# Repeating the keys' reciprocal deviations by transfers instead of by matmuls

### Which function is being tuned?

```python
def _ln(t, w, b):
    m = jnp.mean(t, axis=-1, keepdims=True)
    v = jnp.var(t, axis=-1, keepdims=True)
    return (t - m) * jax.lax.rsqrt(v + EPS) * w + b

k_dca = _ln(kv_dca[:, :, 0], kn_dca_w, kn_dca_b)      # the last 16 keys
k = _ln(kv[..., :HD], kn_w, kn_b)                     # the other 1484 keys
v = kv[..., HD:]
ctx = _attn(qT, k.transpose(0, 2, 1, 3), v.transpose(0, 2, 1, 3))
ctx_dca = _attn(qT, k_dca.transpose(0, 2, 1, 3), v_dca.transpose(0, 2, 1, 3))
ctx = ctx + DCA_WEIGHT * ctx_dca
```

### What was edited?

The units R and their table are gone. The synchronizing engine writes r of a batch to DRAM and reads it back repeated 15 times for a pair of heads, into `r_wide`, and keys are multiplied from SBUF: heads 0 to 7 (g = 0) on VectorE, heads 8 to 15 (g = 1) on GpSimd. Two heads of a pair now take turns in the rows of a quadrant, so that one transfer with the repeats as outermost dimension fills 30 partitions. The first two partitions of each quadrant stay 1. Keys get two buffers, and four of their six units move to the end of the iteration before; an iteration -3 is added. The values are packed 17 columns to a head instead of 32.

```diff
 class Ring:
-    FIRST = -2
-    AHEAD = {KEYS: 2, SCORES: 1, CONTEXT: 0}
+    FIRST = -3
+    AHEAD = {EARLY: 3, KEYS: 2, SCORES: 1, CONTEXT: 0}
 class WideRing(Ring):
-    ORDER = [("S0", SCORES), ("R01", SCORES), ("S1", SCORES), ("R10", SCORES), ("S2", SCORES), ("T1", CONTEXT),
-             ("S3", SCORES), ("R11", SCORES), ("S4", SCORES), ("S5", SCORES), ("S6", SCORES), ("S7", SCORES), ("T0", SCORES),
-             ("S8", SCORES), ("var", KEYS), ("S9", SCORES), ("S10", SCORES), ("S11", SCORES), ("R00", KEYS)]
+    ORDER = [("S0", SCORES), ("S1", SCORES), ("S2", SCORES), ("T1", CONTEXT), ("S3", SCORES), ("var", KEYS), ("S4", SCORES),
+             ("S5", SCORES), ("S6", SCORES), ("S7", SCORES), ("T0", SCORES), ("S8", SCORES), ("S9", SCORES), ("S10", SCORES),
+             ("S11", SCORES)]
 class KeyRing(Ring):
-    ORDER = [("V0", SCORES), ("K00", KEYS), ("K01", KEYS), ("K02", KEYS), ("K10", KEYS), ("K11", KEYS), ("K12", KEYS),
-             ("V1", SCORES), ("V2", SCORES), ("V3", SCORES), ("V4", SCORES), ("V5", SCORES)]
+    ORDER = [("K11", KEYS), ("K12", KEYS), ("V0", SCORES), ("V1", SCORES), ("V2", SCORES), ("V3", SCORES),
+             ("V4", SCORES), ("V5", SCORES), ("K00", EARLY), ("K01", EARLY), ("K02", EARLY), ("K10", EARLY)]
...
         def _(sp):
-            for b in range(1, B):
-                sp.wait_ge(y_turned, b)
-                sh.load_y(sp, a, b)
+            def spread_r(n):
+                sp.wait_ge(newton, 2 * n.b + 2)
+                if n.b > 0:
+                    for g in range(G):
+                        sp.wait_ge(r_loaded[g], 64 * n.b)
+                for c in range(4):
+                    w = VC if c < 3 else VC + DCA
+                    sp.dma_start(r_rows[:, c * VC:c * VC + w], r[32 * c:32 * c + H, 0:w]).then_inc(r_written, 16)
+                sp.wait_ge(r_written, 64 * (n.b + 1))
+                for g in range(G):
+                    if n.b > 0:
+                        sp.wait_ge(k_ready[g], 2 * n.b)
+                    for j in range(4):
+                        rows = r_rows[8 * g + 2 * j:8 * g + 2 * j + 2].unsqueeze(0).broadcast_to([15, 2, SK])
+                        sp.dma_start(r_wide[g][32 * j + 2:32 * j + 32], rows).then_inc(r_loaded[g], 16)
+            for b in range(-3, B - 2):
+                if b + 4 < B:
+                    sp.wait_ge(y_turned, b + 4)
+                    sh.load_y(sp, a, b + 4)
+                if b >= -2:
+                    spread_r(At(b + 2))
...
-            def unit_r(it, n, g, h):
-                ps, full = put_wide(it, f"R{g}{h}")
-                pe.wait_ge(newton, 2 * n.b + 2)
-                for c in (2 * h, 2 * h + 1):
-                    w = VC + DCA if c == 3 else VC
-                    m = pe.matmul(ps[:, c % 2, 0:w], spread[32 * c:32 * c + 32, g, :], r_neg[32 * c:32 * c + 32, 0:w],
-                                  start=True, stop=True)
-                m.then_inc(full, 1)
...
                     if i == 0:
                         pe.wait_ge(q_ready, 2 * n.b + 2)
-                    if i % 2 == 0 and c < 2:
-                        sl, used = D_RING.place(it.plus(-1 if i == 0 else 0), f"R{g}{c}")
-                        pe.wait_ge(wide_free[sl], used + 1)
+                    if i % 6 in (0, 2):
+                        pe.wait_ge(k_ready[g], 2 * n.b + 1 + c)
...
+            def iteration(it, early=True, keys=True, scores=True, context=True, before=True):
+                cur, old = it.plus(1), it.plus(-1)
+                for i in range(12):
+                    unit_es(it, i, scores, context)
+                    if i == 2 and context:
+                        unit_t(it, it, 1)
+                    if i == 7 and scores:
+                        unit_t(it, cur, 0)
+                    if i > 0 and context:
+                        pv(it, i - 1)
+                    if i == 0 and before:
+                        pv(old, 11)
+                    if i < 2 and keys:
+                        unit_k(it, 1, i + 1)
+                    if 2 <= i < 8 and scores:
+                        unit_v(it, i - 2)
+                    if i == 3 and keys:
+                        unit_var(it)
+                    if i >= 8 and early:
+                        unit_k(it, (i - 8) // 3, (i - 8) % 3)
+            for b in range(-3, B):
+                iteration(At(b), early=b < B - 3, keys=-2 <= b < B - 2, scores=-1 <= b < B - 1, context=b >= 0, before=b >= 1)
...
         def _(pool):
+            def normalise(n, g):
+                pool.wait_ge(r_loaded[g], 64 * (n.b + 1))
+                if n.b > 1:
+                    pool.wait_ge(score_full, 12 * (n.b - 2) + 6 * g + 6)
+                pool.tensor_tensor(kT[n.par][g][:, 0:BANK], kc[n.par][:, g, 0:BANK], r_wide[g][:, 0:BANK], ALU.mult).then_inc(k_ready[g], 1)
+                pool.tensor_tensor(kT[n.par][g][:, BANK:MAIN], kc[n.par][:, g, BANK:MAIN], r_wide[g][:, BANK:MAIN], ALU.mult)
+                pool.tensor_tensor(k_dca[n.par][g][:, DROW:DROW + DCA], kc[n.par][:, g, DCOL:KW], r_wide[g][:, MAIN:SK], ALU.mult).then_inc(k_ready[g], 1)
...
+                if keys:
+                    squares(it, 1, 1)
                 if before:
                     divide(old, 1)
+                if keys:
+                    squares(it, 1, 2)
+                if scores:
+                    normalise(cur, 1)
...
         def _(dve):
-            def normalise(it, n, g, h):
-                ps, free = take(it, f"R{g}{h}")
...
+            def normalise(n, g):
...
                 if scores:
                     maxima(it, 4)
                     maxima(it, 5)
+                if keys:
+                    newton_step(new)
+                if scores:
                     maxima(it, 6)
...
                 if scores:
+                    maxima(it, 9)
                     maxima(it, 10)
                 if keys:
-                    newton_step(new)
+                    normalise(new, 0)
                 if scores:
                     maxima(it, 11)
-                if keys:
-                    normalise(it, new, 0, 0)
```

More of the change, by code:

```diff
@@ L37 @@
 KB = KP // 32
+HV = HD + 1
+VW = H * HV + 16
 KB_MAIN = MAIN // 32
@@ L54, in tables @@
     rot, const = np.zeros((128, 128)), np.zeros((128, 128))
-    var_sel, spread = np.zeros((128, G, 32)), np.zeros((128, G, 128))
+    var_sel = np.zeros((128, G, 32))
     own = np.zeros((128, 2))
     for h in range(8):
-        r = 32 * (h // 2) + 2 + 15 * (h % 2)
         one = 32 * (h // 2) + h % 2
-        rot[h * HD:(h + 1) * HD, r:r + 15] = z
+        r = slice(one + 2, 32 * (h // 2 + 1), 2)
+        rot[h * HD:(h + 1) * HD, r] = z
         const[h * HD:(h + 1) * HD, one] = 1.0
-        own[r:r + 15, h % 2] = own[one, h % 2] = 1.0
+        own[r, h % 2] = own[one, h % 2] = 1.0
         for g in range(G):
[L64 to L68, removed]
+            var_sel[r, g, 8 * g + h] = 1.0 / HD
     p = np.arange(128)
@@ L71, in tables @@
     parts = dict(
-        rot=rot, const=const, ones_row=(p[:, None] % 32 < 2), var_sel=var_sel, spread=spread, own=own,
+        rot=rot, const=const, ones_row=(p[:, None] % 32 < 2), var_sel=var_sel, own=own,
         query=np.stack([p < S1, (p >= S1) & (p < PR)], 1), blocks=blocks, dims=p[:, None] % HD == np.arange(HD))
@@ L88, in plus @@
         return At(self.b + k)
-KEYS, SCORES, CONTEXT = range(3)
+EARLY, KEYS, SCORES, CONTEXT = range(4)
 class Ring:
-    FIRST = -2
-    AHEAD = {KEYS: 2, SCORES: 1, CONTEXT: 0}
+    FIRST = -3
+    AHEAD = {EARLY: 3, KEYS: 2, SCORES: 1, CONTEXT: 0}
     def __init__(self, slots):
@@ L157, in __init__ @@
         self.y = sb("y", [128, KB, 32])
-        self.kc = sb("kc", [128, G, KP])
-        self.v_dca = [sb(f"v_dca{i}", [128, H, 2 * HD]) for i in range(2)]
+        self.kc = [sb(f"kc{i}", [128, G, KP]) for i in range(2)]
+        self.v_dca = [sb(f"v_dca{i}", [128, VW]) for i in range(2)]
         self.m_rows = [sb(f"m_rows{g}", [128, 2, 128]) for g in range(G)]
@@ L268, in _ @@
             pool.memset(sh.y[:, KB_MAIN:KB, :], 0.0).then_inc(zeroed, 1)
-            pool.memset(sh.kc[:, :, MAIN:DCOL], 0.0)
-            pool.memset(sh.kc[:, :, KW:KP], 0.0)
             for i in range(2):
+                pool.memset(sh.kc[i][:, :, MAIN:DCOL], 0.0)
+                pool.memset(sh.kc[i][:, :, KW:KP], 0.0)
                 pool.memset(sh.v_dca[i][:], 0.0)
@@ L449, in attention @@
         var_sel = sh.part("var_sel").rearrange("p (g c) -> p g c", g=G)
-        spread = sh.part("spread").rearrange("p (g r) -> p g r", g=G)
         yT = [sb(f"yT{i}", [128, KP]) for i in range(3)]
@@ L454, in attention @@
         k_dca = [[sb(f"k_dca{i}{g}", [128, 128]) for g in range(G)] for i in range(2)]
-        v = [sb(f"v{i}", [128, KT, H, 2 * HD]) for i in range(2)]
+        v = [sb(f"v{i}", [128, KT, VW]) for i in range(2)]
         q_cur = [sb(f"q_cur{i}", [128, 2 * G, PR]) for i in range(2)]
@@ L463, in attention @@
         newt = sb("newt", [128, VC + DCA])
-        r_neg = sb("r_neg", [128, VC + DCA])
```

(172 more changed lines are left out.)

### Where does the old version spend its time?

The page is one execution under the profiler, slowest core; times in us unless marked ns, Lnnn a source line. Parts: engine busy times, 40 slices in busy tenths (PEclk is TensorE's granted clock), DMA queues, the critical chain, the costliest instruction groups (busy, mean ns, idle before and its releaser), DMA issues. The chain is left out here.

```text
span 1626.5 us, 65863 instructions
## 1 busy us (share of the span) xinstructions
PE 1462.1 (90%) x30511; PEld 958.7 (59%) x30511; DVE 897.4 (55%) x1379; ACT 714.3 (44%) x1046; POOL 357.7 (22%) x565
## 2 busy tenths in 40 slices
PE   2558999999999999999999999999999844999858
PEld 2412666666666666666666666666666734456417
DVE  4335666666666666666666666666666235312312
ACT  2212555555555555555555555555555411110103
POOL 0012223323222233322223333222231021000000
PEclk9767999999999999999999999999999965999959
DMA  4021111121111111111111121111100084000181
GB/s 99 0 38 20 22 22 23 27 36 23 22 23 22 22 23 32 31 22 23 22 22 22 23 35 28 22 22 23 22 4 3 3 223 102 0 1 4 31 184 46
DMA packets 234737, 55.85 MB, mean 34 GB/s; under 512 B 204320, under 2 KB 233824, under 8 KB 234464
## 3 DMA queue, kind: packets, MB, share of 16 engines
q1 hardware_dynamic: 234464, 51.64, 16.3%
HBM read 49.78 MB, written 1.84 MB: 32 GB/s over the span
## 5 line engine op out<-in xcount | busy, mean ns | idle before, releaser
L766 ACT ACTIVATE a_pt<-score 128x896 f32<-128x896 f32 x384 | 352.7, 918 | 252.0 <-PE score L598 180.3
L920 DVE TENSOR_REDUCE a_m_part<-wide 112x2 f32<-112x1024 f32 x256 | 313.8, 1226 | 252.6 <-PE wide L579 252.6
L598 PE MATMUL score<-a_q_max,a_kT 32*128 32x112 f32 x6144 | 441.5, 282 | 4.3 <-ACT a_pt L766 4.1
L579 PE MATMUL wide<-a_kT,a_q_cur 32*112 32x512 f32 (+1 forms) x1536 | 419.8, 622 | 12.6 <-DVE a_kT L907 9.8
L598 PEld LDWEIGHTS score<-a_q_max,a_kT 32*128 32x128 f32 x6144 | 373.3, 186 | 6.4 <-ACT a_pt L766 6.4
L843 POOL TENSOR_TENSOR a_sq<-kc 128x512 f32<-128x512 f32 x192 | 198.4, 1040 | 187.6 <-ACT kc L781 98.4
L655 PE MATMUL acc<-a_pt,a_v 128*32 128x56 f32 x12288 | 231.9, 216 | 0.0
L655 PEld LDWEIGHTS acc<-a_pt,a_v 128*32 128x32 f32 x12288 | 174.7, 110 | 95.9 <-issue 65.9
L579 PEld LDWEIGHTS wide<-a_kT,a_q_cur 32*112 32x112 f32 x1536 | 106.4, 171 | 190.2 <-issue 121.3
L533 PE MATMUL key<-a_yT,wk 128*32 128x512 f32 (+1 forms) x1536 | 201.4, 597 | 14.9 <-ACT kc L781 8.5
L546 PE MATMUL key<-wv,a_yT 128*32 128x256 f32 x3008 | 201.7, 381 | 0.0
(11 more groups left out here) (226 smaller groups left out, 1549.9 us busy)
## 6 DMA issues: line engine op xcount, KB each, us to landing
y<-in_ctx_dram SPq DMA_DIRECT2D x128, 184.0 KB
w_up<-in_Wg_dram SPq DMA_DIRECT2D x16, 352.0 KB
w_up<-in_Wu_dram SPq DMA_DIRECT2D x16, 352.0 KB
w_down<-in_Wd_dram SPq DMA_DIRECT2D x16, 352.0 KB
y<-in_ctx_dram SPq DMA_DIRECT2D x128, 1.5 KB
y<-in_ctx_dram SPq DMA_DIRECT2D x128, 2.0 KB
q_x<-in_x_dram SPq DMA_DIRECT2D x1, 1792.0 KB, 8.0
x_tokens<-in_x_dram SPq DMA_DIRECT2D x1, 1792.0 KB, 7.8
```

Source lines behind the costliest of these rows:

```text
L579: m = pe.matmul(ps[0:PR, j % 2, 0:w], q_cur[n.par][r, g, :], kT[n.par][g][r, c * BANK:c * BANK + w], start=True, stop=True)
L598: m = pe.matmul(score[:, j % 2, k * PR:(k + 1) * PR], kT[it.par][g][r, t * 128:(t + 1) * 128], q_max[g][r, 0, :], start=True, stop=(t < KT ...
L766: act.activation(pt[e % 2][:].rearrange("p j k q -> p j (k q)"), score[:, :, 0:4 * PR], ACT.Exp).then_inc(probs_done, 1)
L920: ins = dve.tensor_reduce(m_part[g][0:PR, pairs, c], ps[0:PR], AX.X, ALU.max)
```

### How fast was the old version?

| | before |
|---|---|
| median of 3 runs | 1633.6 us (1630.94 to 1636.79) |
| profiled execution | 1628.3 us, span 1626.5 us |
| TensorE busy | 1462.1 us (90%) |
| VectorE busy | 897.4 us (55%) |
| ScalarE busy | 714.3 us (44%) |
| GpSimd busy | 357.7 us (22%) |
| queue q1 | 51.64 MB, 16.3% of 16 engines |
| stretch 600 to 1000 us: TensorE, VectorE, ScalarE, GpSimd busy | 396.76, 261.71, 224.86, 117.02 of 400 us, granted clock 1.00 |

### What was predicted before the run?

The prediction took TensorE to set the pace in the batches: 1633.6 us, less 100 for the repeat units, plus 12 ahead of the first context, less 5 of waits, gives about 1541 us, between 1520 and 1578.

### What happened to the run time?

The kernel now needs 4.7% less time.

| | before | after |
|---|---|---|
| median | 1633.88 us (1630.94 to 1636.79) | 1557.32 us (1555.29 to 1560.49) |
| ratio, 95% interval | | 0.9533 (0.951 to 0.9557) |
| profiled execution, span | 1628.3 us, 1626.5 us | 1560.49 us, 1558.7 us |
| TensorE, VectorE, ScalarE, GpSimd busy | 1462.1, 897.4, 714.3, 357.7 us | 1394.4, 863.1, 714.2, 498.8 us |
| queue q1 | 51.64 MB | 100.68 MB |

The profiled execution of before lies 5.6 us under its median and that of after 3.2 us above, so the two traces differ by 67.8 us.

The account below looks back on a forecast made before the run.

Parts of the forecast that it names:

- the main term: In the batches, taking the four repeat matmul units off TensorE was to save 100 us.
- two smaller terms: Waits on normalised keys, 5 us returned; DRAM round trip in the iterations ahead of the first context, 12 us added.
- TensorE sets the pace, and the other engines already keep up with the new one: In the batches, TensorE limits; a step without a repeat unit already lasts 2.48 us with no wait marked.
- The four units are worth their slots: In each batch, four repeat units hold TensorE 0.78 us each until the next work: 100 us over 32 batches.
- A few microseconds return from waits on the normalised keys: At TensorE's waits for normalised keys, a gain of 5 us in the sum.
- The round trip through DRAM is hidden in full batches, and costs 12 us ahead of the first context: Transfers of 10 to 12 us a batch, hidden in full batches; 12 us for the iterations ahead of the first context.
- the rival in which they come too late in every batch: Repeated reads, queued behind the context's small packets, land 4 us beyond slack every batch: 1670 us; chance of slower 0.08.
- VectorE loses half of its normalising, and GpSimd gains about 3 us a batch: Normalising of keys: VectorE sheds half, GpSimd takes about 1484 elements, about 3 us a batch, being busy a fifth of the span.

### Why was the prediction right, and which term was mis-sized?

The main cause of the gain is TensorE's time. The change takes four matmul units a batch, which repeated the reciprocal deviations over the rows of the heads, off the engine that sets the pace. With matmuls of the same shapes put back on other operands, and the transfers, both normalising engines and the early keys left as changed, the kernel took 1634.47 us (ratio to before 1.0005, 0.9979 to 1.0031): all of the 76.6 us were gone. The forecast of 1541 us (1520 to 1578) had the direction and the place; 1557.3 us lies in its range, 16 us behind its middle. That it came so near is in part luck: the main term was 23 us too large and 9 us of loss in the last batch were not foreseen, while two smaller terms erred by 6 to 8 us each to the other side.

- TensorE sets the pace, and the other engines already keep up with the new one: shown, with a narrow margin on VectorE. After the change TensorE was busy 400.00 of 400 us inside the batches and waited for nothing. With VectorE normalising all heads, instead of half of them on GpSimd, the kernel was 11.1 us slower (1568.45 us), and TensorE waited 7.9 us for maxima of VectorE.
- The four units are worth their slots, the time from a unit's first matmul to the next work, 4 x 0.78 x 32 = 100 us: this is the term that was mis-sized. Put back, they cost 77.2 us in the median, and 73.3 us over the 31 batches before the last in the trace, 2.36 us a batch. The unit's first matmul began before the scores ahead of it had ended by the profile (705.10 against 705.34 us), so its slot holds time that the next work could not have had. A better difference stood in the trace before: from the start of a step's scores to the product behind them, 1.70 us with the unit and 1.09 us without. Taken so, the four units of a batch add up to 2.57 us, 80 us over 31 batches, still 6 us above the measured price. The Trainium skill ("TensorEngine Tiling (Array Packing)", Tiling Modes, Key Properties) says that different tiles of the array can work in parallel. The trace agrees as far as starts show it: this unit, on rows 64 to 127, began 0.37 us after the scores on rows 0 to 63 before it, where the products, on all 128 rows, began 0.54 us after such scores. The overlap of 0.24 us itself rests on ends that the profile models.
- A few microseconds return from waits on the normalised keys, 5 us in the sum: the kernel before took 1109.07 us for its first 31 batches, and 1097.56 us with the changed way of normalising and the matmuls back. So what is not matmul gave 11.5 us there. Before the change TensorE waited for normalised keys 32 times, 9.8 us in all, of which 1.1 us lie ahead of the first context; the 8.7 us that are left make up most of it, and the rest was not traced further.
- The round trip through DRAM is hidden in full batches, and costs 12 us ahead of the first context: the hiding is shown. VectorE waited for the transfers in the first two batches, 10.2 us together, and never again. The cost was too high: the first context score came 4.3 us later. The margin is not wide: in the first batch VectorE could start 9.6 us after the deviations were ready (124.83 to 134.38 us), and in a full one it starts 11.9 us after (719.77 to 731.69 us), so about 2 us are left, an estimate from these two. How late the transfers could land before TensorE noticed was not tried, so the rival in which they come too late in every batch is refuted only at their present time.
- VectorE loses half of its normalising, and GpSimd gains about 3 us a batch, neither of which entered the sum: VectorE's multiplications fell from 128.1 to 91.2 us, by less than a third, since the one of 16 columns now takes 1.03 us (see the last section), and GpSimd's took 120.9 us, 3.8 us a batch.
- Not foreseen: the last batch gave back 8.9 us. It ran at a granted clock of 0.54 where it had 0.89 before, and took 38.47 instead of 29.54 us. With four small matmuls of no use in each of the 22 steps of the last three iterations that have no keys or values, the clock stayed at 1.00, the last batch took 27.80 us, and the kernel 1546.27 us, 11.0 us less than the change alone. So idling there cost the clock: after the change TensorE idles for 0.58 to 0.69 us in most of these steps from the third-last iteration on, and for 0.39 us in the first steps of the last batch. The missing repeat matmuls are not what brought this on: with them put back the last batch ran at 0.54 all the same and took 38.34 us. The new order of keys and values remains as the likely reason: it leaves 22 steps at the end without them instead of 18, among them the four right before the last batch, which had held units of values. That is argued, not shown.

The two traces differ by 67.8 us: -73.3 for the matmuls, -11.5 for waits and the rest of the 31 batches, +4.3 ahead, +8.9 in the last batch and +3.7 behind it (this last within the spread of that part between executions). These stretches cover the whole span, so their sum must come out, but for rounding; what the experiment adds is the split of the 84.8 us into the first two.

### What carries over to other kernels?

Price a unit of TensorE's work by the distance between two events around it, with and without the unit, and not by its own busy time (109.9 us here, for 77.2 us of gain) or by the gap from its first instruction (100 us): its neighbours overlap it. A round trip through DRAM cost the full batches here nothing, since work for its latency lay between; look for its price in the first batches of the pipeline. After a change to the order of work look at the tail of the pipeline, where TensorE may now idle and lose its clock; feeding it there paid 11.0 us here, more than it cost.

### What did the runs show of the hardware?

TensorE's clock fell after steps with idle time and did not come back in that batch although the engine was then busy: in the last batch after the change it was busy 37.28 of 38.47 us, and the granted clock was 0.54, that is, nearly always the lower level of 1.2 GHz. The same 16 score matmuls took 2.05 us there and 1.15 us at 1.00. The whole batch took 27.80 us where added matmuls had kept the clock at 1.00.

VectorE and GpSimd block each other once both operands of VectorE lie in SBUF. Before the change VectorE read r from PSUM, and GpSimd's 192 squares took 1037 to 1044 ns each. Afterwards one in each batch takes 1.60 us, and a VectorE multiplication of 16 columns takes 1.03 us where the shortest took 0.168 us: it ends as the square beside it does. The first line is from before the change, the others from after it (timeline of both engines).

```profile
L843 POOL TENSOR_TENSOR a_sq<-kc x192: 1037/1040/1044, 103.9 to 1228.7; 128x512 f32<-128x512 f32 x192
...
L785 POOL TENSOR_TENSOR a_sq<-kc x192: 1038/1040/1599, 102.4 to 1137.2; 128x512 f32<-128x512 f32 x192
...
732.29 1.17 DVE L863 TENSOR_TENSOR a_kT<-kc,a_r_wide 128x972 f32<-128x972 f32 x1
732.78 1.60 POOL L785 TENSOR_TENSOR a_sq<-kc 128x512 f32<-128x512 f32 x1 [1.76 <-ACT kc L729]
733.37 1.03 DVE L864 TENSOR_TENSOR a_k_dca<-kc,a_r_wide 128x16 f32<-128x16 f32 x1
734.33 1.10 DVE L875 TENSOR_REDUCE a_m_part<-wide 112x2 f32<-112x920 f32 x1
```

The square begins 0.68 us before the VectorE multiplication of 732.29 ends (733.46) and runs 0.56 us longer than alone; then the short multiplication lasts until the square has ended (734.40 against 732.78 + 1.60 = 734.38). The Trainium skill ("SBUF — State Buffer", Who interferes with whom) says that a VectorE instruction with two inputs in SBUF contends with a GpSimd instruction that reads SBUF, and that the contention is an exclusive lock, so that the order of issue decides which of the two is blocked; the trace agrees, in both orders, the first to within 0.12 us.
